# Turning node and state blocks: from DMA transposes to VectorE with a trip through DRAM, and to TensorE

### What is the reference?

```python
A = (adj != 0).astype(x.dtype)
h = relu(layernorm(x))                       # x: 64 x 128 x 128, fp32
for i in range(3):
    m = einsum('bnd,de->bne', h, weight[i])
    aggr = einsum('bst,bsd->btd', A, m)
    gi, gh = aggr @ w_ih.T + b_ih, h @ w_hh.T + b_hh
    r, z = sigmoid(i_r + h_r), sigmoid(i_z + h_z)
    h = (1 - z) * tanh(i_n + r * h_n) + z * h
return x + h
```

### What does the change do?

The host now hands over `x` in two layouts (nodes and features on the partitions), the adjacency in groups, `w_ih` already turned beside the layer weights, and `w_hh` with the biases; the output is written with features on the partitions and turned by the host. The addition of `x` happens in that layout. The loops are unrolled, and buffers go round in slots. The items run in a skewed order. For eleven first-layer node sets and twelve first-layer states, VectorE turns blocks of 32x32, and a write to DRAM and a read back put the blocks where they belong; five first-layer node sets and twenty states are turned by TensorE in fp16 and copied out of PSUM by VectorE.

```diff
-    flip(nodes16[:, 1, it.j, 0, :], state16[:, 1, it.j, 0, :], ...)    # sp.dma_start_transpose, hi and lo
+ORDER = ([(1, 0), (1, 1), (1, 2), (1, 3), (2, 0), (2, 1), (1, 4), (2, 2), (3, 0), (1, 5), (2, 3), (3, 1)]
+         + [i for g in range(6, GROUPS) for i in ((1, g), (2, g - 2), (3, g - 4))]
+         + [(2, GROUPS - 2), (2, GROUPS - 1)] + [(3, g) for g in range(GROUPS - 4, GROUPS)])
+TURNED_FIRST = range(5)
+BOUNCED_FIRST = [g for g in range(GROUPS) if g not in TURNED_FIRST]
+BOUNCED_STATES = [(1, g) for g in range(3, GROUPS - 1)]
+TURNED_STATES = [i for i in ORDER if i[0] < LAYERS and i not in BOUNCED_STATES]
...
+            def flip(what):                                                  # VectorE
+                dve.transpose(flipped[:, k % SLOTS, :].rearrange("p (i a s) -> p i a s", i=GPG, s=Q),
+                              src.rearrange("p (a i d) -> p i a d", i=GPG, d=Q)).then_inc(s_flip, 1)
...
+            def write_flipped(what):                                         # DMA queue of SyncE
+                for j in range(GPG):
+                    sp.dma_start(bounce[k].rearrange("(i d) (j x) -> j d i x", i=GPG, j=GPG)[j],
+                                 flipped[j * Q:(j + 1) * Q, k % SLOTS, :].rearrange("d (i x) -> d i x", i=GPG)
+                                 ).then_inc(s_landed[k % SLOTS], 16)
+            def read_back(what):
+                if layer == 0:
+                    sp.dma_start(parts[:, 0, g % SLOTS, :], bounce[k]).then_inc(landed(what)[0], 16)
+                    return
+                dst = nodes[:, layer, g % SLOTS, :].rearrange("p (a j d) -> p j a d", j=GPG, d=Q)
+                for j in range(GPG):
+                    sp.dma_start(dst[:, j], bounce[k].rearrange("p (j a d) -> j p a d", j=GPG, d=Q)[j]
+                                 ).then_inc(landed(what)[0], 16)
...
             def turn(it):                                                    # TensorE
-                for b in range(GPG):
-                    cols = slice(b * P, (b + 1) * P)
-                    m = pe.transpose(ps_turn[:, cols], state[:, 1, it.j, cols], ident[:, :])
+                for c in (0, 1):
+                    for b in range(GPG):
+                        m = pe.transpose(turned16(c, b), part(layer, g, c)[:, b * P:(b + 1) * P], ident16[:, :])
...
+            def turned_nodes(it):                                            # VectorE
+                dve.tensor_copy(nodes[:, layer, g % SLOTS, :], ps_turn[:, :].bitcast(F16)).then_inc(s_nodes, 1)
+            def with_x(it):
+                dve.tensor_tensor(bank[:, :], x_turned[:, g % SLOTS, :], bank[:, :], ALU.subtract).then_inc(s_with_x, 1)
-                    pe.transpose(ps_r[0][:, g * P:(g + 1) * P], wih_rows[:, g, :], ident[:, :])
+                pe.matmul(products[g][:, 0:LAYERS * P], w_in_sb[:, g * P:(g + 1) * P], w_in_sb[:, GATES * P:],
+                          start=True, stop=True).then_inc(s_prod[g], 1)
```

More of the change, by code:

```diff
@@ L35 @@
 P = 128
+Q = 32
 GPG = 4
@@ L78 @@
[L78 to L96, removed]
+GROUPS = 16
@@ new lines, with steps_of @@
+BOUNCED_STATES = [(1, g) for g in range(3, GROUPS - 1)]
+TURNED_STATES = [i for i in ORDER if i[0] < LAYERS and i not in BOUNCED_STATES]
+def steps_of(early, ahead):
+    return {g: early.get(g, AT[1, g] - ahead) for g in range(GROUPS)}
+STATS_A = steps_of({0: -1, 1: -1, 2: 0, 3: 1, 4: 2, 5: 3, 6: 4, 7: 5}, 11)
+STATS_B = steps_of({0: -1, 1: -1, 2: 0, 3: 1, 4: 2, 5: 3, 6: 4, 7: 5}, 10)
+SHIFT = steps_of({0: -1, 1: -1, 2: 0, 3: 1, 4: 2, 5: 3, 6: 5}, 9)
+ADJACENCY = steps_of({0: -1, 1: 0, 2: 1, 3: 2, 4: 4, 5: 7}, 3)
@@ new lines, with at_step @@
+LOAD_X_TURNED = {g: 3 + g if g < SLOTS else AT[3, g - SLOTS] + 3 for g in range(GROUPS)}
+FLIP = {(0, g): 6 if g == 5 else AT[1, g] - 4 for g in BOUNCED_FIRST} | {i: AT[i] + 3 for i in BOUNCED_STATES}
+BOUNCES = sorted(FLIP, key=lambda what: (FLIP[what], -what[0]))
+BOUNCE_NO = {what: k for k, what in enumerate(BOUNCES)}
+TURN_USERS = sorted([(m, 1, (0, g)) for g, m in TURN0.items()] + [(AT[i] + 3, 0, i) for i in TURNED_STATES])
+TURN_USERS = [what for _, _, what in TURN_USERS]
+def at_step(table, m):
+    return [k for k, step in table.items() if step == m]
@@ L98, in build @@
+def build(nc, x_n, x_f, adj, w_in, w_hid, out):
     with ExitStack() as ctx:
@@ L196, in build @@
         block = ctx.enter_context(nc.Block())
         def wait_before(eng, s, value):
[L200 to L213, removed]
@@ L215, in group_columns, with done, count, splits @@
-        def group_columns(group):
-            return bass.ds(group * N, N)
-        x_src, adj_src = x.rearrange("g n d -> n g d"), adj.rearrange("g s t -> s g t")
+            if value > 0:
+                eng.wait_ge(s, value)
+        def done(layer, g):
+            return AT[layer, g] + 1 if g >= 0 else 0
+        def count(among, what):
+            return sum(1 for i in ORDER[:AT[what] + 1] if among(i))
+        def splits(what):
+            return count(lambda i: i[0] < LAYERS, what)
@@ new lines, in turns, with part, node_graph, node0_part @@
+        def turns(what):
+            return count(lambda i: i in TURNED_STATES, what)
+        def part(layer, g, c):
+            return parts[:, layer, g % SLOTS, c * N:(c + 1) * N]
+        def node_graph(layer, g, c, b):
+            return nodes[:, layer, g % SLOTS, c * N + b * P:c * N + (b + 1) * P]
+        def node0_part(g, c):
+            return nodes[:, 0, g % SLOTS, c * N:(c + 1) * N]
+        def part0(g, c):
+            return parts[:, 0, g % SLOTS, :].rearrange("p (j c g s) -> p c g j s", j=GPG, c=2, g=GPG)[:, c]
@@ new lines, in columns0, with turned16, each, landed @@
+        def columns0(t):
+            return t.rearrange("p (g j s) -> p g j s", g=GPG, j=GPG)
+        def turned16(c, b):
+            return ps_turn[:, :].bitcast(F16)[:, c * N + b * P:c * N + (b + 1) * P]
+        def each(step):
+            for m in range(ITEMS + LAG):
+                step(m, [ORDER[m - i] if 0 <= m - i < ITEMS else None for i in range(LAG + 1)])
+        def landed(what):
+            layer, g = what
+            ahead = [b for b in BOUNCES[:BOUNCE_NO[what] + 1] if b[0] == layer and b[1] % SLOTS == g % SLOTS]
+            return s_back[layer][g % SLOTS], 16 * len(ahead) * (1 if layer == 0 else GPG)
@@ L221, in _, with wait_parts0, wait_turn_free @@
+        def wait_parts0(eng, g):
+            if g in TURNED_FIRST:
+                eng.wait_ge(s_parts0, g + 1)
+            else:
+                eng.wait_ge(*landed((0, g)))
+        def wait_turn_free(pe, what):
+            i = TURN_USERS.index(what)
+            if i > 0:
+                layer, g = TURN_USERS[i - 1]
+                if layer == 0:
+                    pe.wait_ge(s_parts0, g + 1)
+                else:
+                    pe.wait_ge(s_nodes, turns((layer, g)))
         @block.sync
@@ L245, in parts0 @@
[L245 to L273, removed]
-                    if st.m in LOAD_ADJ_AT:
-                        sp.wait_ge(s_adj, (q + 1) * BATCH * 16 + LOAD_ADJ_AT[st.m] * 16)
-                        load_adj((q + 2) * BATCH + LOAD_ADJ_AT[st.m], s_adj)
@@ L278, in _, with load_x @@
-            setup()
-            for m in range(LAG):
-                step(Step(0, m), 0, False)
-            for q in range(batches):
-                last = ITEMS - 1 if q == batches - 1 else None
-                for m in range(LAG, ITEMS + LAG):
-                    step(Step(q, m, last=last), q, last is None)
-            sp.wait_ge(s_store, groups * 16)
-        def source(it):
-            return 0 if it.layer == 1 else 1
+            def load_x(g):
+                wait_before(sp, s_normed, (g - X_SLOTS + 1) * GPG)
+                sp.dma_start(x_all[:, g % X_SLOTS, :], x_n[:, g, :]).then_inc(s_x[g % X_SLOTS], 16)
@@ new lines, in store, with step @@
+            def store(g):
+                sp.wait_ge(s_state, done(LAYERS, g))
+                sp.dma_start(out[:, g, :], result[:, g % SLOTS, :]).then_inc(s_store[g % SLOTS], 16)
+            def step(m, back):
+                for what in at_step(FLIP, m - 1):
+                    read_back(what)
+                if back[2] is not None and back[2][0] == LAYERS:
+                    store(back[2][1])
+                for what in at_step(FLIP, m):
+                    write_flipped(what)
+                for g in at_step(LOAD_X, m):
+                    load_x(g)
+                for g in at_step(LOAD_ADJ, m):
+                    load_adj(g)
+                for g in at_step(LOAD_X_TURNED, m):
+                    load_x_turned(g)
@@ L290, in _ @@
+            for g in range(SLOTS):
+                load_x(g)
+                load_adj(g)
+            each(step)
+            for i in range(SLOTS):
+                sp.wait_ge(s_store[i], GROUPS // SLOTS * 16)
         @block.tensor
@@ L295, in product @@
                 if first_use:
-                    pe.wait_ge(s_whi, gate + 1)
-                pe.matmul(bank[:, :], wh, hi, start=first, stop=False)
```

(271 more changed lines are left out.)

552 lines of the change are left out of this document (282 added, 270 removed).

### Where does the old version spend its time?

One profiled execution on the slowest core, in us unless ns is written; L12 is line 12 of the kernel. 1 busy time (PEld: TensorE's weight loads), 2 busy tenths in 40 slices (PEclk: granted clock), 3 DMA queues, 4 the chain that ended last, 5 costly groups with the idle time before them and its releaser, 6 DMA issues.

```text
span 248.4 us, 4703 instructions
## 1 busy us (share of the span) xinstructions
PE 232.6 (94%) x1370; PEld 121.2 (49%) x1370; DVE 178.7 (72%) x380; ACT 183.0 (74%) x316; POOL 160.7 (65%) x185
## 2 busy tenths in 40 slices
PE   7759889999999999999999999999999999999971
PEld 4334345454455554545555545454555554545530
DVE  0985758698877578798866777889677565665754
ACT  3274897888888587988888669899887686867640
POOL 4344787759875758588976586688867656464320
PEclk9986999999999999999999999999999999999997
DMA  7990013464665425545536342335236242423113
GB/s 195 291 282 4 4 37 67 98 141 118 138 127 127 114 59 130 120 125 128 131 107 148 84 95 53 63 63 105 43 75 135 65 106 46 81 45 63 24 55 114
DMA packets 74156, 24.87 MB, mean 100 GB/s; under 512 B 48746, under 2 KB 74096, under 8 KB 74144
## 3 DMA queue, kind: packets, MB, share of 16 engines
q1 hardware_dynamic: 73616, 24.33, 42.8%
q0 software_dynamic: 128, 0.20, 0.3%
q10 hardware_dynamic: 400, 0.20, 0.3%
HBM read 8.98 MB, written 4.19 MB: 53 GB/s over the span
## 4 chain that ended last, share of the span: by engine, by line
PE 86%; DVE 7%; ACT 3%; POOL 1%; issue 1%; DVEq 0%; ACTq 0%; POOLq 0%
PE ps_r L297 8%; PE ps_z L298 8%; PE ps_r L301 8%; PE ps_z L297 8%; PE ps_z L301 8%; PE ps_r L298 8%; PE ps_u L349 4%; PE ps_n L387 4%; PE ps_u L350 4%; PE ps_n L389 4%; PE ps_n L388 4%; PE ps_n L297 4%; PE ps_n L301 4%; PE ps_n L298 4%; PE ps_turn L397 3%; PE ps_turn L306 1%
## 5 line engine op out<-in xcount | busy, mean ns | idle before, releaser
L732 POOL TENSOR_TENSOR kept<-z_sb,state 128x512 f32<-128x512 f32 x48 | 61.0, 1271 | 50.6 <-ACT z_sb L473 44.9
L636 DVE SCALAR_TENSOR_TENSOR ps_n<-z_sb,ps_n 128x512 f32<-128x512 f32 x48 | 33.4, 695 | 48.3 <-ACT ps_n L486 48.1
L486 ACT ACTIVATE ps_n<-ps_n,biases,back_scale 128x512 f32<-128x512 f32 x48 | 36.0, 750 | 38.8 <-PE ps_n L389 38.8
L479 ACT ACTIVATE r_sb<-ps_r,gate_bias,back_scale 128x512 f32<-128x512 f32 x48 | 37.1, 772 | 4.7 <-PE ps_r L301 4.7
L473 ACT ACTIVATE z_sb<-ps_z,gate_bias,back_scale 128x512 f32<-128x512 f32 x48 | 37.1, 773 | 0.0
L737 POOL TENSOR_TENSOR state<-state 128x512 f16<-128x512 f32 x32 | 37.0, 1156 | 0.0
L629 DVE SCALAR_TENSOR_TENSOR ps_n<-ps_n,bhn_scaled,r_sb 128x512 f32<-128x512 f32 x48 | 35.9, 749 | 0.0
L622 DVE SCALAR_TENSOR_TENSOR u<-ps_u,u 128x512 f16<-128x512 f32 x48 | 32.8, 684 | 2.9 <-ACT u L491 1.4
L644 DVE SCALAR_TENSOR_TENSOR state<-ps_n,kept 128x512 f32<-128x512 f32 x48 | 33.2, 691 | 1.6
L457 ACT ACTIVATE normed<-x_all,shift,inv_std 128x128 f32 (+1 forms) x64 | 27.3, 493 | 4.4 <-POOL shift L719 4.4
L349 PE MATMUL ps_u<-adj_one,nodes 128*128 (+1 forms) x192 | 27.1, 222 | 2.6 <-POOL nodes L723 2.0
(11 more groups left out here) (103 smaller groups left out, 484.1 us busy)
## 6 DMA issues: line engine op xcount, KB each, us to landing
x_all<-in_x SPq DMA_DIRECT2D x16, 256.0 KB, 3.9
adj_int<-in_adj SPq DMA_DIRECT2D x16, 256.0 KB, 4.2
out_h<-x_all SPq DMA_DIRECT2D x16, 256.0 KB, 2.3
nodes<-state SPq DMA_TRANSPOSE x64, 2.4
state<-nodes SPq DMA_TRANSPOSE x24, 2.5
wih_rows<-in_L_gnn_w_ih ACTq DMA_DIRECT2D x1, 192.0 KB, 3.8
wl_rows<-in_L_gnn_weight SPq DMA_DIRECT2D x1, 192.0 KB, 3.4
whh_rows<-in_L_gnn_w_hh POOLq DMA_DIRECT2D x1, 192.0 KB, 5.3
```

The source lines that it names most:

```text
L479: act.activation(r_sb[:, :], ps_r[it.parity][:, :], ACT.Sigmoid, bias=gate_bias[:, R:R + 1], scale=back_scale[:, R:R + 1]).then_inc(s_r, 1)
L486: act.activation(bank[:, :], bank[:, :], ACT.Tanh, bias=biases[:, NN:NN + 1], scale=back_scale[:, NN:NN + 1]).then_inc(s_tanh, 1)
L636: dve.scalar_tensor_tensor(out=ps_n[it.parity][:, :], in0=z_sb[:, it.parity, :], scalar=1.0, in1=ps_n[it.parity][:, :], op0=ALU.subtract, ...
L732: pool.tensor_tensor(kept[:, it.parity, :], z_sb[:, it.parity, :], state[:, source(it), it.j, :], ALU.mult).then_inc(s_kept, 1)
```

### How fast was the old version?

| | before |
|---|---|
| median of three runs | 250.64 us |
| profiled execution | 250.35 us |
| its span | 248.4 us |
| mean granted TensorE clock | 0.979 |
| busy: TensorE, VectorE, ScalarE, GpSimd | 232.6, 178.7, 183.0, 160.7 us |
| share of the chain that ended last: TensorE, VectorE | 86%, 7% |
| DMA transposes for nodes, for first states | 64 at 2.4 us, 24 at 2.5 us from issue to landing |

### Faster or slower?

Slower: a run takes 3.4% more time than it did.

The kernel takes 259.16 us (258.25 to 259.42) against 250.63 us before: a ratio of 1.034, 95% interval 1.0299 to 1.0382. It is slower by about 8.5 us; 248 with a range of 242.5 to 255.5 had been forecast.

What follows compares the result with a forecast made beforehand. TensorE was taken to bound the kernel wherever the layers run. 250.6 - 4.5 (start) + 2.5 (TensorE) - 1.3 (end) + 2 (VectorE) made about 249, less another microsecond 248 us; range 242.5 to 255.5 in 8 of 10.

Steps and rivals of the forecast that it cites:

- the term for the end: Kernel's end: the last turn and the VectorE operation waiting for it become one addition ahead of the store, about -1.3 us.
- VectorE full: VectorE, per three items: two block turns and one copy add 3.0 to 3.6 us to 10.2 to 10.8, filling 13.4 us.
- overrun by 2 us: VectorE's steps: the skewed order spreads its work evenly, but some steps overrun, allowed 2 us over the run.
- its worst case: Strongest way to the other side: VectorE becomes the bound, 14.2 us per group over about eleven groups, some 9 us more, 256 us.
- the two guesses: VectorE's copy of 1,024 fp16 elements out of PSUM: about 1.2 us, perhaps half if 16-bit data go faster.
- the start's looser waits: Start of the kernel: looser waits may return another microsecond, taking about 249 us to 248.
- The first aggregation: Start: turned weights, one load for both factors and untransposed biases move it from 18.05 to about 13.5 us, gaining 4.5.
- A state's turn on TensorE: TensorE: twenty state turns of eight fp16 blocks, 0.45 us each, add 9.0 us; with the other turns, net +2.5 us.
- the DMA transposes cost nothing on the path: DMA transposes the change takes away: no matmul waits for them, so removing them gains nothing.

### Why was the prediction wrong: the bank, not the work?

**The main cause.** The change adds `x` to a third-layer item before the operation that frees the item's PSUM bank. The candidate gate has two such banks in turn, so TensorE's product for the item two later waits. With nothing else altered than the addition put behind that operation, and so done on the result in SBUF, the kernel took 251.5 us in place of 259.16, a ratio to the kernel before of 1.007 in place of 1.034, with VectorE's work unchanged (213.7 against 213.3 us). So about 7 of the 8.5 us lie in the place of one 0.69 us operation.

**The step that failed: the term for the end.** The prediction counted the addition as a gain: at the end of the kernel it replaces a turn and the operation behind it, 1.3 us. It judged the operation by the last item only, and never asked where it stands for the other fifteen. Before, VectorE wrote such an item's state by 137.02 us and the next product into its bank began at 138.02, so 1.0 us was to spare:

```profile
134.55 0.60 PE L397 MATMUL ps_turn<-ident,state 128*128 128x128 f32 x4
136.33 0.69 DVE L644 SCALAR_TENSOR_TENSOR state<-ps_n,kept 128x512 f32<-128x512 f32 x1
138.02 0.38 PE L297 MATMUL ps_n<-state,w_hi 128*128 128x512 f16 x1
```

The change took away 0.44 us of that room, the length of the third-layer turn at 134.55 us, which TensorE used to do between the two. In the run with the addition put behind, the result is there at 100.07 us and the product starts at 100.63, 0.56 us to spare:

```profile
99.38 0.69 DVE L689 SCALAR_TENSOR_TENSOR result<-kept,ps_n 128x512 f32<-128x512 f32 x1
100.63 0.38 PE L322 MATMUL ps_n<-parts,w_hi 128*128 128x512 f16 x1
```

In the kernel after, the addition and the gap behind it take 0.83 us (from 98.02 to 98.85 us). The difference, about 0.3 us, is what TensorE waits: a step, from the start of one item's aggregation to that of the next, of 4.78 us became 5.11, and later 5.18. Twelve such steps lie between items 11 and 47 and make 5.0 us (167.20 against 162.19 us with the addition behind). At the end the expected 1.3 us did not come either: 14.10 us from the last aggregation, against 14.20 before and 12.63 with the addition behind, since it also holds up VectorE's operation that multiplies the last item's reset gate in (TensorE's wait for it is 2.6 us, 1.7 with the addition behind).

**VectorE full: the wrong fear.** The prediction held that VectorE, filled to 13.4 us of the 13.4 that three items take by block turns and copies, would overrun by 2 us, and as its worst case that it would become the bound, at 256 us. The time came out near that figure, for another reason. With 19 of the 23 block turns cut from 1.23 to 0.20 us each, VectorE worked 11 us less and idled 11.7 us more in front of the operation that waits for ScalarE's tanh (34.0 against 22.3), while the time stayed at 259.14 us and nearly all the third-layer steps at 5.11 to 5.19. The sizes were about right (1.23 us against 1.2 forecast, 0.68 us for the copy out of PSUM, the lower of the two guesses, 1.2 us or half of it), but the engine has room for them: with the addition put behind it was busy 18.79 of 20 us, from 100 to 120 us, while TensorE never stopped. The chain that ended last, 46% VectorE, also misled here: it followed the queue of operations in front of the bank, and went back to 77% TensorE when one of them moved.

**Of the 16-bit copies** the Trainium skill says (VectorE: DVE Perf Modes, section "Why PSUM operands drop a tier") that an operand in PSUM allows at most the mode of two 16-bit elements a cycle, and none of it for fp32. The trace agrees: 1,024 fp16 elements took 678 ns, 384 fp32 elements 558 ns before.

**The first items, a second step that failed.** With the addition put behind, the kernel is still 3.5 us over the forecast (251.5 against 248), and the largest loss left is here: the prediction expected one microsecond back from the start's looser waits, and the first eleven items took 6.5 us more (61.48 against 54.97). One wait stands out, 5.0 us in which TensorE stood in front of the four turns of first-layer nodes for GpSimd's split; the turns before the change needed only the normalised nodes. Putting these turns later cut that wait to 1.2 us, yet gave only some 1.5 us (257.71 against 259.16), because waits for the copy and for DRAM took its place. Part of the rest is work: ten turns of eight fp16 blocks (0.44 us each) fall in these steps, where four of four fp32 blocks, 0.44 us each at full clock, did before. These six more make 2.6 us. What holds up the rest was not settled; with the addition put behind and the turns put later the third item's step is still 7.66 us, against 5.78 before.

**What was right.** The first aggregation moved from 18.05 to 13.62 us, 4.4 us against 4.5 forecast. A state's turn on TensorE takes 0.44 us (steps of 4.33 become 4.77), as worked out. That the DMA transposes cost nothing on the path agrees with the traces, though no run put them back alone: before, none of TensorE's waits was for a DMA, and a step without a turn lasts 4.33 us with them and without them. With the addition put behind and the first-layer turns put later, the kernel is level with the one before, 250.01 us and a ratio of 0.9998 (0.9974 to 1.0022). So even mended the change as a whole wins nothing that can be measured: the 4.4 us of the start go again in the first eleven items (58.79 us in that run, against 54.97).

### What carries over to other kernels?

When an operation is moved into a pipelined loop, look for what its place holds up, above all the release of a buffer that the busiest engine wants next, and compare its length with the room that the step has there. Free the bank first and finish the value in SBUF. And test whether an engine is full by taking work from it before believing its share of the chain: VectorE at 94% busy cost nothing here, and one badly placed operation cost about 7 us.

### What did the runs show of the hardware?

A plain fp16 copy of 1,024 elements within SBUF was hardly faster than a block turn of the same size, 1.04 and 1.42 us (medians of two sources) against 1.23. In the run with plain copies, VectorE's and GpSimd's timelines show why:

```profile
96.15 1.16 POOL L831 TENSOR_TENSOR parts<-state,parts 128x512 f16<-128x512 f32 x1
96.56 1.03 DVE L717 COPY flipped<-parts 128x1024 f16<-128x1024 f16 x1
...
105.60 1.15 POOL L831 TENSOR_TENSOR parts<-state,parts 128x512 f16<-128x512 f32 x1
105.62 1.41 DVE L717 COPY flipped<-nodes 128x1024 f16<-128x1024 f16 x1
```

Both copies end 0.28 us after the GpSimd operation beside them (97.59 after 97.31, 107.03 after 106.75), wherever they began, and so do the other 21, within 0.02 us. The adjacency operations, 455 ns in the kernel after, took 978 ns in the run with short block turns, with no change of their own. There ten of the fifteen ended 0.27 to 0.29 us after a GpSimd operation too, as this one (97.09 after 96.81):

```profile
95.64 1.17 POOL L835 TENSOR_TENSOR parts<-state,parts 128x512 f16<-128x512 f32 x1
95.79 1.30 DVE L621 TENSOR_SCALAR adj_one<-adj_int 128x512 f16<-128x512 int32 x1
```

The Trainium skill says (SBUF — State Buffer, section "Who interferes with whom") that VectorE's fastest copies and GpSimd share a pair of ports, which one of them holds for a whole instruction; these rows of the two copies agree. The block turns kept to 1.20 to 1.24 us.

The granted clock differed too. Before, it was 0.57 from 18 to 24 us, near the lower of its two levels (1.2 of 2.4 GHz), with products following each other every 0.43 us in place of 0.22; from 12 to 18 us, in front of it, it was 0.86, and TensorE worked 3.09 of 6 us there. After, it was 1.00 in both stretches, with 4.42 of 6 us worked in the first. In the run with the addition put behind it was 0.72 from 12 to 18 us with 5.00 of 6 us worked, so the work of that stretch alone does not tell the two apart.
